# A decoder layer on one core: the cross-attention weights' fold moves behind the self-attention, and the front's rings and queues are arranged anew

## The chip, the cores and the metric

The kernel runs on one core of a Trainium2 chip. The metric is device time in microseconds (us) for one execution of the whole layer; lower is better. Engines are named PE (matmuls), DVE, ACT, POOL and SP (which only issues DMAs and waits); "SPq" marks DMA issues of SP.

## What is computed

Two sequences of 1024 tokens with 256 features, float32. The reference, cut to its core:

```python
x = x + attn(layernorm(x))      # causal, 16 heads of 16, with relative position tables pek, pev
x = x + xattn(layernorm(x), ctx)# 16 heads of 64; ctx is 2 x 77 x 192
x = x + ffn(layernorm(x))       # 8 experts, first choice, capacity 256

# attn
scores = (Q @ K.T + Q @ pek[idx].T) / 4        # idx: clipped distance
out = (softmax(scores) @ V + softmax(scores) @ pev[idx]) @ Wo.T
# xattn
q, k, v = x @ Wq, context @ Wk, context @ Wv
out = softmax(q @ k.T / 8) @ v @ Wo + bo
```

The cross-attention's weights are folded: since `ctx` is small, the kernel forms G = Wq (ctx Wk)^T per head, so that scores are `h2 @ G`, and U = (ctx Wv) Wo per head, so that the output is `weights @ U`.

## The kernel before, in words

**Front.** The 2048 tokens go in `GROUPS` = 4 groups of 512 (`BANK`). For each group DVE normalises (`normalise`), PE transposes into `hT` (`turn_normalised`), and in four parts j = 0 to 3 (numbered u = 4g + j) PE projects half of Q or K, ACT copies to `full` and casts the first bf16 term, DVE subtracts (`rest`), ACT casts the second term, DVE forms the third. The three terms lie in `parts`, a ring of four, and SP stores them to memory as `qparts` and `kparts` (`store_parts`); ACT waits on `s_parts[j]` for the store of the group before. Then PE projects V. POOL loads stacked terms back as `q6` and `k6`, six DMAs each (`load_q`, `load_k`), one for each slot of `Q_SLOTS` and `K_SLOTS`, every one into 16 partitions. Relative scores of the first step (`rel_scores`, `rel_copy`, eight pairs of heads) follow group 2; SP writes them to `rel` in memory (`write_rel`, quads c = 0 to 3, `rel_out` has two halves) and reads them back skewed as `bias` (`read_bias`). POOL writes a border of 4 MB into `rel` at the start.

**The fold.** 34 units, each a few small matmuls on PE into one of two banks and one copy, even units on ACT, odd ones on DVE: six `k` and `v` units (`XKV`), twelve `g`, sixteen `u`. `units_at(g, j)` puts them between the projections of groups 1 to 3. `g` and `u` results go to `staged`, a ring of `STAGED` = 8, and SP stores them to `gmat` and `umat` in memory. SP loads them as `g_sb` and `u_sb` behind the self-attention, with `wo_sb` and the residual `xr`.

**Self-attention.** 16 steps in the order `STEPS`, each 128 queries of 16 heads against the keys up to them. PE, DVE and ACT work through scores, minimum, exponential, transposes and values; the lists `PAIR_AT`, `QUARTER_AT` and `VALUES_AT` fix the order. POOL merges the band and issues later queries and keys.

**Behind it.** `fold_values`, `turn_back`, `finish` of the last two steps; then the output projection in four groups (`turn_o`, `copy_o`, normalisation, `turn_h2`), then the cross-attention by tiles of 128 tokens (`cross_scores`), which waits for G and U, then the experts.

Every engine's order is that of its program; semaphores (`s_...`) tie them. A DMA adds 16 to its semaphore. `used(...)` and `free_bank` name the last reader of a PSUM bank.

## Time and profile before

| | us |
|---|---|
| median of 3 runs | 929.23 (925.25 to 933.56) |
| the profiled execution, its own time | 922.61 |
| its span | 920.9 |
| PE busy | 737.9 (80%) |
| DVE busy | 570.2 (62%) |
| ACT busy | 473.0 (51%) |
| POOL busy | 231.1 (25%) |
| mean granted clock of PE | 0.929 |

The profiled execution is one among several and has its own time; start times in the rows below are counted from the start of its span. The lines of a timeline give start and duration, the engine, the line of the kernel, the operation, what it writes and reads, how often it repeats (x), and in brackets the idle time ahead of it and what ended it.

### The profile page before, as it was taken

How to read it: one execution, taken by the hardware profiler on the slowest of the kernel's cores; microseconds unless marked ns; L12 is line 12 of the kernel's file. 1: busy time of each engine (PE TensorE's matmuls, PEld its weight loads, DVE VectorE, ACT ScalarE, POOL GpSimd, SP SyncE). 2: the span in 40 equal slices, each digit the busy share in tenths (PEclk: the TensorE clock that was granted, in tenths of full speed). 3: DMA queues.
4: the chain of work that ended last, by engine and by line, in shares of the span. 5: the costliest groups of instructions: out<-in, count | busy, mean ns of one | idle time of the engine just before them, and what ended most of it. 6: DMA issues, size and time to landing. Idle time of an engine off the chain costs nothing.

```text
span 920.9 us, 20109 instructions
## 1 busy us (share of the span) xinstructions
PE 737.9 (80%) x7718; PEld 530.6 (58%) x7718; DVE 570.2 (62%) x1544; ACT 473.0 (51%) x1276; POOL 231.1 (25%) x340
## 2 busy tenths in 40 slices
PE   4577076887989979996898999996869999999354
PEld 2364043565666756674676667764647777777343
DVE  5334013877868668884776888873466777776231
ACT  2143033776867757774676777762025565555010
POOL 2104000231140433652334131220240022212233
PEclk9889579999999999997999999999879999999587
DMA  9836957238475696788757544321935001000231
GB/s 283 297 131 131 172 167 256 74 93 241 148 207 176 194 253 188 227 200 215 247 159 241 166 159 153 103 60 26 309 113 217 15 35 45 23 26 24 101 104 66
DMA packets 108702, 139.12 MB, mean 151 GB/s; under 512 B 8396, under 2 KB 98157, under 8 KB 107840
## 3 DMA queue, kind: packets, MB, share of 16 engines
q1 hardware_dynamic: 100208, 115.13, 39.9%
q0 software_dynamic: 8400, 22.71, 10.7%
q8 instruction: 62, 1.02, 0.5%
q14 instruction: 32, 0.26, 0.1%
HBM read 80.63 MB, written 59.66 MB: 152 GB/s over the span
## 4 chain that ended last, share of the span: by engine, by line
PE 52%; DVE 9%; DMA 7%; issue 6%; ACT 5%; POOL 3%; DVEq 0%; POOLq 0%; SPq 0%; ACTq 0%
PE ps L1497 10%; PE ps L1677 8%; PE ps L1643 7%; PE ps L1518 7%; PE ps L1535 6%; PE ps L1486 4%; DMA bias<-rel 3%; ACT prob L866 3%; PE ps L1383 2%; PE ps L1659 2%; PE ps L1548 2%; DMA rel<-rel_out 1%; DVE picked L1096 1%; DVE far L1070 1%; DMA xin<-slots 1%
## 5 line engine op out<-in xcount | busy, mean ns | idle before, releaser
L866 ACT ACTIVATE prob<-ps,low 128x1024 f32<-128x1024 f32 (+7 forms) x256 | 191.1, 756 | 33.1 <-DVE low L1074 32.7
L1497 PE MATMUL ps<-idf,prob 128*128 128x128 f32 x1152 | 175.4, 280 | 5.7 <-DVE pT L1086 3.7
L1497 PEld LDWEIGHTS ps<-idf,prob 128*128 128x128 f32 x1152 | 129.9, 142 | 32.3 <-issue 18.1
L880 ACT COPY bandT<-ps 128x384 f32<-128x384 f32 (+3 forms) x192 | 91.9, 478 | 98.2 <-PE ps L1497 96.8
L1486 PE MATMUL ps<-k,q 96*128 96x512 bf16 (+3 forms) x384 | 105.3, 332 | 19.0 <-ACT prob L866 16.3
L1074 DVE CUSTOM_DVE_ANT_0 ps<-ps,bias,far 128x384 f32<-128x384 f32 x160 | 100.2, 626 | 5.7
L694 POOL TENSOR_SCALAR_AFFINE_SELECT bandT<-bandT 128x512 f32<-128x512 f32 x48 | 30.6, 637 | 289.4 <-PE ps L1518 289.4
L1070 DVE TENSOR_REDUCE far<-ps 128x1 f32<-128x640 f32 (+4 forms) x160 | 88.3, 552 | 20.9 <-PE ps L1486 13.8
L931 ACT ACTIVATE xp<-ps,xlow 128x77 f32<-128x77 f32 x256 | 78.8, 360 | 31.6 <-DVE xlow L1195 31.6
L1086 DVE COPY pT<-ps 128x512 f32<-128x512 f32 (+3 forms) x132 | 72.2, 547 | 32.1 <-PE ps L1497 31.1
L816 ACT COPY rel_out<-ps 128x512 f32<-128x512 f32 (+1 forms) x128 | 72.0, 566 | 16.7 <-PE ps L1383 11.1
L653 POOL DMA_DIRECT2D q<-qparts x96 | 53.5, 564 | 95.8 <-DMA kparts<-parts 78.5
L1535 PE MATMUL ps<-bandT,pvt 128*64 128x64 f32 x1920 | 69.3, 225 | 7.2 <-POOL bandT L697 6.6
L1535 PEld LDWEIGHTS ps<-bandT,pvt 128*64 128x64 f32 x1920 | 60.9, 138 | 22.4 <-POOL bandT L697 9.1
L1643 PE MATMUL ps<-g_sb,h2T 128*128 128x462 f32 (+1 forms) x192 | 71.3, 522 | 0.7 <-issue 0.7
L1677 PE MATMUL ps<-u_sb,xpT 128*128 128x256 f32 (+1 forms) x320 | 71.8, 379 | 0.0
L1677 PEld LDWEIGHTS ps<-u_sb,xpT 128*128 128x128 f32 (+1 forms) x320 | 59.7, 190 | 7.7 <-issue 0.2
L697 POOL TENSOR_TENSOR bandT<-bandT 128x512 f32<-128x512 f32 x48 | 60.9, 1269 | 4.0
L931 ACT ACTIVATION_READ_ACCUMULATOR xp<-ps,xlow 128x1 f32 x256 | 61.7, 241 | 0.0
L1383 PE MATMUL ps<-p,q 96*128 96x256 bf16 (+1 forms) x256 | 48.1, 271 | 11.9 <-DVE picked L1096 8.2
L1643 PEld LDWEIGHTS ps<-g_sb,h2T 128*128 128x128 f32 x192 | 36.1, 195 | 30.1 <-issue 26.8
L1486 PEld LDWEIGHTS ps<-k,q 96*128 96x128 bf16 x384 | 35.2, 100 | 29.5 <-ACT prob L866 23.8
(161 smaller groups left out, 1085.9 us busy)
## 6 DMA issues: line engine op xcount, KB each, us to landing
bias<-rel SPq DMA_DIRECT2D x48, 768.0 KB, 6.0
rel<-rel_out SPq DMA_DIRECT2D x56, 512.0 KB, 4.1
q<-qparts POOLq DMA_DIRECT2D x96, 64.0 KB, 4.0
slots<-blank SPq DMA_DIRECT2D x1, 4112.0 KB, 14.1
xin<-slots SPq DMA_DIRECT2D x8, 514.0 KB, 3.3
rel<-border POOLq DMA_DIRECT2D x1, 4096.0 KB, 21.4
bias<-rel SPq DMA_DIRECT2D x8, 512.0 KB, 4.8
qparts<-parts SPq DMA_DIRECT2D x8, 384.0 KB, 7.8
```

What stands on the lines that cost most here:

```text
L816: nc.scalar.copy(rel_out[:, c % 2, 2 * pos:2 * pos + 2, lo:REL], ps[:, bank_of["pair", st, pair], :].rearrange("p (s j) -> p s j", j=REL)[ ...
L866: nc.scalar.activation(probs_of(n, 0, (i + 1) * P), score(n), ACT.Exp, bias=low[:, h % 4:h % 4 + 1], scale=-1.0).then_inc(s_exp, 1)
L880: ins = nc.scalar.copy(to, ps[:, T_BANK + bank, (a - k0) * P:(z - k0) * P].rearrange("p (k n) -> p k n", n=P))
L931: ins = nc.scalar.activation(xp[:, t % 2, h * NCTX:(h + 1) * NCTX], ps[:, n, at:at + NCTX], ACT.Exp, bias=xlow[:, t % 2, h:h + 1], scale=-1.0,
L1070: nc.vector.tensor_reduce(far[:, h % 2:h % 2 + 1], score(n)[:, 0:w0], AX.X, ALU.min).then_inc(s_far, 1)
L1074: nc.vector.tensor_tensor_reduce(s, s, bias[:, h, BAND - (K - w0):BAND], 1.0, first, ALU.add, ALU.min, low[:, h % 4:h % 4 + 1]).then_inc(s ...
L1086: ins = nc.vector.tensor_copy(to, ps[:, T_BANK, (a - k0) * P:(z - k0) * P].rearrange("p (k n) -> p k n", n=P))
L1486: mm = pe.matmul(score(n)[:, n0:n1], q6[:, st % 3, h, :], k6[:, h, at:at + n1 - n0], start=True, stop=True)
L1497: mm = pe.transpose(ps[:, T_BANK + bank, (kb - k0) * P:(kb - k0 + 1) * P], probs_of(n, kb * P, (kb + 1) * P), idf[:, :])
L1535: mm = pe.matmul(ps[64 * e:64 * e + 64, bank_of["quarter", st, g], a * 64:(a + 1) * 64].rearrange("p (h q) -> p h q", q=4), pvt[:, blk, (P ...
L1643: mm = pe.matmul(ps[:, n, 0:(h1 - h0) * NCTX], h2T[:, kc, t * P:(t + 1) * P], g_sb[:, kc, t // TPB, h0 * NCTX:h1 * NCTX], start=(kc == 0), ...
L1677: mm = pe.matmul(ps[:, 6 + t % 2, 0:D], xpT[0:w, t % 2, c, :], u_sb[0:w, t // TPB, c, :], start=(c == 0), stop=(c == XCH - 1))
```

## The change

The fold leaves the front. Its 34 units are reordered (`k`, `v`, then `u`, then `g`): the first six follow the last step's scores, the sixteen `u` stand between `fold_values`, `values`, `turn_back` and `rel_values` of the last two steps, and three `g` units follow each `turn_o` of the output projection. Context weights are loaded into the place of `k6` (`kx`), `xo_w` and `xq_w` into that of `bias`. `g` results are copied straight to `g_sb`, without `gmat`; `u` results still go through `umat`. All of ACT's copies of `g` units are its own; of the others DVE still has the odd ones.

In the front `parts` is a ring of eight, the identity has its own semaphore, the weights are loaded earlier, the tables' casts stand between the first parts, and ACT makes a small copy at the start. Queries of steps 0 to 2 and the first keys are loaded by SP at fixed places between `store_parts`. The border is written in two halves. The pairs of relative scores stand at (g, j) = (2, 2) to (3, 1) (`REL_AT`). The six slots are in another order, which pairs the same terms, and `p6` is loaded by three DMAs. `zb` and its memset go. The SBUF tensors have other places. `wo_sb`, `bo` and `xr` are loaded during the last step.

```diff
-Q_SLOTS = (0, 0, 1, 1, 0, 2)
-K_SLOTS = (0, 1, 0, 1, 2, 0)
+Q_SLOTS = (0, 0, 0, 1, 1, 2)
+K_SLOTS = (0, 1, 2, 0, 1, 0)
+SLOT_RUNS = ((0, 3), (3, 5), (5, 6))
...
+PARTS = 8
...
-    gmat = nc.dram_tensor("gmat", (P, KC, BATCH, XK), F32)
...
+        parts = sb("parts", [P, PARTS, TERMS, BANK], BF16, early)
...
+        kx = sb("kx", [STACK, HEADS, SEQ // 2], F32, turning)
...
+        XU = len(units)
+        for kc in range(KC):
+
+            units += [("g", kc, range(h, min(h + 6, XH), 2)) for h0 in range(0, XH, 6) for h in (h0, h0 + 1)]
         XUNITS = len(units)
...
+        xq_w, xo_w = bias[:, 0:INNER // P, 0:D], bias[:, INNER // P:2 * INNER // P, 0:D]
...
+        REL_AT = {(2, 2): (0, 1), (2, 3): (2, 3), (3, 0): (4, 5), (3, 1): (6, 7)}
...
+            load_x(0)
+            sp.dma_start(idf[:, :], ident).then_inc(s_id, 16)
+            for n, (dst, src) in enumerate(((wq_sb, wqT), (wk_sb, wkT), (wv_sb, wvT))):
+                sp.dma_start(dst[:, :, :], src.rearrange("(c p) n -> p c n", p=P)).then_inc(s_w, 16)
+                if n == 0:
+                    load_x(1)
...
+            for u in range(2):
+                store_parts(u)
+            sp.wait_ge(s_pkd, 16)
+            for n0, n1 in SLOT_RUNS:
+                sp.dma_start(p6[n0 * HD:n1 * HD, :], pparts.ap()[0:n1 - n0].rearrange("t d j -> (t d) j")).then_inc(s_p6, 16)
+            for u in range(2, 8):
+                store_parts(u)
+            for u in (0, 1, 4, 5):
+                sp.wait_ge(s_parts[u], 16)
+            load_q(sp, 0)
+            store_parts(8)
+            for u in (2, 3, 6, 7):
+                sp.wait_ge(s_parts[u], 16)
+            load_k(sp, 0)
+            store_parts(9)
+            load_q(sp, 1)
+            store_parts(10)
+            write_rel(0, 0)
+            store_parts(11)
+            write_rel(0, 1)
+            store_parts(12)
+            write_rel(0, 2)
+            sp.wait_ge(s_pad[0], 32)
+            read_bias(0, 0)
+            store_parts(13)
+            write_rel(0, 3)
+            for c in range(1, QUADS):
                 read_bias(0, c)
-            for j in range(1, 4):
-                store_parts(GROUPS - 1, j)
+            load_q(sp, 2)
+            for u in range(14, 16):
+                store_parts(u)
+            sp.wait_ge(s_pad[1], 16)
             for st in range(1, LAST + 1):
                 for c in range(QUADS):
...
+            sp.wait_ge(s_s, LAST * HEADS)
+            for n, src in ((0, xwk), (8, xwv)):
+                for c in range(2):
+                    sp.dma_start(kx[:, n + 4 * c:n + 4 * c + 4, 0:D],
+                                 src[c * CTXC:(c + 1) * CTXC, :].rearrange("p (m f) -> p m f", f=D)).then_inc(s_xkv, 16)
+            sp.dma_start(kx[:, 0:2, (BANK + P) // 2:(BANK + P) // 2 + CK], ctxT.rearrange("(c p) n -> p c n", p=CTXC)
+                         ).then_inc(s_xkv, 16)
+            sp.wait_ge(s_min, LAST * HEADS + 1)
+            sp.dma_start(xo_w, xwo.rearrange("(c p) n -> p c n", p=P)).then_inc(s_xo, 16)
             sp.dma_start(wo_sb[:, :, :], woT.rearrange("(c p) n -> p c n", p=P)).then_inc(s_wo, 16)
             sp.dma_start(bo[:, :], xbo.broadcast_to([P, D])).then_inc(s_wo, 16)
-            for g in range(2):
-                sp.dma_start(xr[:, g], x_v[g]).then_inc(s_xr[g], 16)
-            sp.dma_start(g_sb[:, :, :, :], gmat.ap()).then_inc(s_g, 16)
+            sp.wait_ge(s_rv, 4 * LAST + 4)
+            for g in range(GROUPS):
+                sp.dma_start(xr[:, GT * g:GT * (g + 1), :], x_v[g]).then_inc(s_xr[g], 16)
+                if g == 1:
+                    sp.dma_start(xq_w, xwqT.rearrange("(c p) n -> p c n", p=P)).then_inc(s_xq, 16)
+
             whole = XK // P
             for b in range(BATCH):
+                for n in range(XKV + STAGED * b, XKV + STAGED * (b + 1)):
+                    sp.wait_ge(s_xwc[n % 2], n // 2 + 1)
+                    sp.dma_start(*unit_store(n)).then_inc(s_gu[staged_at(n)[0]], 16)
+                for k in range(STAGED):
+                    sp.wait_ge(s_gu[k], 16 * (b + 1))
...
-            for k in range(2):
-                pool.wait_ge(s_parts[k], 16 * 2)
-            load_q(0)
-            load_q(1)
-            for k in range(2, 4):
-                pool.wait_ge(s_parts[k], 16 * 2)
-            load_k(0, 0, len(K_SLOTS))
-            for k in range(4):
-                pool.wait_ge(s_parts[k], 16 * 4)
...
+            act.wait_ge(s_set, 1)
+            nc.scalar.copy(rrec[:, 0:1], half[:, 0:1]).then_inc(s_warm, 1)
...
-                        if u >= 4:
-
-                            act.wait_ge(s_parts[j], 16 * (u // 4))
...
+                        if u >= PARTS:
+
+                            act.wait_ge(s_parts[u % PARTS], 16 * (u // PARTS))
+                        nc.scalar.copy(parts[:, u % PARTS, 0, :], full[:, u % 2, :]).then_inc(s_hi, 1)
...
-            copy_out(LAST)
+            def copy_unit(n):
+
+                act.wait_ge(s_xw, n + 1)
+                if n >= XKV + STAGED and units[n][0] == "u":
+
+                    act.wait_ge(s_gu[staged_at(n)[0]], 16 * staged_at(n)[1])
+                dst, src, scale = unit_copies(n)
+                nc.scalar.activation(dst, src, ACT.Copy, scale=scale).then_inc(s_xwc[n % 2], 1)
+
+            for n in range(0, XU, 2):
+                if n == XKV + 4:
+                    copy_out(LAST)
+                copy_unit(n)
...
+            for n in range(XKV):
+                fold_unit(n)
             fold_values(LAST - 1)
             for half_c in range(2):
                 values(LAST, QUADS - 1, half_c)
+            for n in range(XKV, XKV + 2):
+                fold_unit(n)
             turn_back(LAST - 1)
+            for n in range(XKV + 2, XKV + 4):
+                fold_unit(n)
             for g in range(4):
                 rel_values(LAST, g)
+                fold_unit(XKV + 4 + g)
             fold_values(LAST)
+            for n in range(XKV + 8, XKV + 10):
+                fold_unit(n)
             turn_back(LAST)
+            for n in range(XKV + 10, XU):
+                fold_unit(n)
 
             pe.wait_ge(s_on, TILES + 1)
             pe.wait_ge(s_wo, 32)
@@ -1610,6 +1676,8 @@
                     mm.then_inc(s_h2t[kc], 1)
 
             turn_o(0)
+            for n in g_units(0):
+                fold_unit(n)
...
+                if g + 1 < GROUPS:
+                    for n in g_units(g + 1):
+                        fold_unit(n)
```

In DVE's program the odd units' copies stand in the same way: 1, 3, 5 ahead of `add_folded` of step 14, then one or two each between `finish`, `pick` and `add_folded`.

## Rows read from the trace of the kernel before

**Rows 1.** The page's slices of the span, 23 us each

```profile
PE   4577076887989979996898999996869999999354
...
DMA  9836957238475696788757544321935001000231
```

**Rows 2.** Busy time by stage: start:end, then engines, granted clock, DMA share, GB/s

```profile
0.00:50.00 50.00, 23.28 (x85) 14.97 (x86) 21.32 (x59) 13.14 (x23) 8.09 (x15) 0.89 0.91 296
50.00:112.00 62.00, 33.30 (x161) 22.03 (x159) 18.07 (x37) 15.89 (x29) 11.37 (x20) 0.80 0.67 121
112.00:161.40 49.40, 35.74 (x124) 19.53 (x124) 14.30 (x27) 16.24 (x29) 0.00 (x0) 0.81 0.67 219
630.85:645.70 14.85, 6.04 (x122) 4.02 (x121) 4.97 (x12) 0.85 (x2) 0.00 (x0) 0.91 0.25 63
645.70:682.50 36.80, 26.68 (x128) 22.02 (x129) 23.06 (x66) 4.49 (x8) 14.82 (x13) 0.82 0.54 184
```

**Rows 3.** Timeline of the first group: start us, us, engine, line, operation

```profile
14.82 5.39 PE L1437 MATMUL ps<-hT,wq_sb 128*128 128x512 f32 x8 [1.93 <-DVE hT L1018]
...
18.53 0.60 ACT L835 ACTIVATE full<-ps 128x512 f32<-128x512 f32 x1 [4.33 <-PE ps L1437]
...
22.14 0.69 DVE L1032 TENSOR_TENSOR parts<-rest,parts 128x512 bf16<-128x512 f32 x1
...
29.36 1.98 PE L1437 MATMUL ps<-hT,wq_sb 128*128 128x512 f32 x4 [1.38 <-DVE hT L1018]
```

**Rows 4.** Timeline, first keys' loads: issue on POOL and the longest stall behind them

```profile
82.13 3.33 POOL L661 DMA_DIRECT2D k<-kparts  x6
...
113.87 0.59 ACT L857 ACTIVATE staged<-ps 77x512 f32<-77x512 f32 x1 [22.27 <-DMA gmat<-staged]
```

**Rows 5.** First keys' loads, DMA of the tile k in that stretch

```profile
DMA to landing us min/median/max: 9.5/19.3/27.3
```

**Rows 6.** DMA queues in 87 to 112 us: kind, packets, MB, share

```profile
q0 software_dynamic: 750, 2.68, 84.6%
q1 hardware_dynamic: 1014, 0.86, 19.7%
```

**Rows 7.** Timeline, a copy held by a write of scores' bias, and the first score

```profile
126.84 1.07 ACT L816 COPY rel_out<-ps 128x512 f32<-128x512 f32 x2 [2.00 <-DMA rel<-rel_out]
...
161.45 1.02 PE L1486 MATMUL ps<-k,q 96*128 96x512 bf16 x4 [1.27 <-DVE zb L1056]
```

**Rows 8.** Timeline, units of the fold on PE and a copy

```profile
31.18 3.32 PE L1410 MATMUL ps<-ctx_sb,xk_w 96*128 96x154 f32 x24
...
63.13 1.42 PE L1416 MATMUL ps<-xkT,xq_w 64*128 64x154 f32 x12
...
138.67 1.10 PE L1423 MATMUL ps<-xo_w,xvT 64*77 64x256 f32 x8
...
140.45 0.59 ACT L857 ACTIVATE staged<-ps 77x512 f32<-77x512 f32 x1
```

**Rows 9.** Timeline, last step and what follows it

```profile
611.01 2.28 SPq L564 DMA_DIRECT2D bias<-rel  x2
...
630.85 0.41 PE L1518 MATMUL ps<-bandT,x 128*17 128x128 f32 x8
...
640.11 0.37 SPq L585 DMA_DIRECT2D wo_sb<-in_woT  x1
...
645.68 1.94 PE L1598 MATMUL ps<-idf,x 128*128 128x128 f32 x8 [6.35 <-issue]
```

**Rows 10.** Timeline of the output projection, groups 0 and 1, and the first cross scores

```profile
654.49 1.29 DVE L1166 TENSOR_TENSOR x<-ps,xr 128x512 f32<-128x512 f32 x2 [6.92 <-PE ps L1621]
...
656.43 3.72 PE L1621 MATMUL ps<-wo_sb,oT 128*128 128x256 f32 x16 [1.10 <-DVE oT L1153]
...
660.96 1.28 DVE L1166 TENSOR_TENSOR x<-ps,xr 128x512 f32<-128x512 f32 x2
...
682.52 6.73 PE L1643 MATMUL ps<-g_sb,h2T 128*128 128x462 f32 x12 [0.72 <-issue]
```

More of the change, by code:

```diff
@@ L152, in decoder_layer @@
+        turning.close()
         late = ExitStack()
-        wo_sb = sb("wo_sb", [P, KC, D], F32, late)
-        xr = sb("xr", [P, 2, GT, D], F32, late)
+        xp = sb("xp", [P, 2, XK], F32, late)
+        xpT = sb("xpT", [P, 2, XCH, P], F32, late)
+        tokrow = sb("tokrow", [P, RING, ROWW], F32, late)
+        sb("to_k6_end", [P, 80], F32, late)
+        u_sb = sb("u_sb", [P, BATCH, XCH, D], F32, late)
+        g_sb = sb("g_sb", [P, KC, BATCH, XK], F32, late)
+        sb("to_picked_end", [P, 192], F32, late)
@@ L496, in unit_store @@
                 at = XORDER.index(hs[0]) * NCTX
-                return gmat.ap()[:, kc, :, at:at + len(hs) * NCTX], \
-                    staged[:, staged_at(n)[0], 0:len(hs) * CK].rearrange("p (b n) -> p b n", b=BATCH)
-            _, b_, hs = what
+                dst = g_sb[:, kc, :, at:at + len(hs) * NCTX].rearrange("p b (h k) -> p h b k", k=NCTX)
+                return dst, bank[:, 0:len(hs) * CK].rearrange("p (h b k) -> p h b k", b=BATCH, k=NCTX), 1.0
+            return staged(n), ps[0:NCTX, S_BANK + 2 + n % 2, :].rearrange("p (h f) -> p h f", f=D), 1.0
+        def unit_store(n):
+            _, b_, hs = units[n]
             first, second = XORDER.index(hs[0]), XORDER.index(hs[1])
@@ L894, in _ @@
             for st in range(LAST + 1):
+                if st == 0:
+                    act.wait_ge(s_mid, 4 * GROUPS)
+                    act.wait_ge(s_lo, 4 * GROUPS)
                 if st == 1:
-                    for k in range(4):
-                        act.wait_ge(s_parts[k], 16 * 4)
-                    for k in range(STAGED):
-                        act.wait_ge(s_gu[k], 16 * ((XUNITS - XKV - 1 - k) // STAGED + 1))
+                    for k in range(PARTS):
+                        act.wait_ge(s_parts[k], 16 * 2)
                 for h in range(HEADS):
@@ L1121, in _ @@
             for st in range(LAST + 1):
+                if st == 0:
+                    dve.wait_ge(s_mid, 4 * GROUPS)
+                    dve.wait_ge(s_lo, 4 * GROUPS)
                 if st == 1:
-                    for k in range(4):
-                        dve.wait_ge(s_parts[k], 16 * 4)
-                    for k in range(STAGED):
-                        dve.wait_ge(s_gu[k], 16 * ((XUNITS - XKV - 1 - k) // STAGED + 1))
+                    for k in range(PARTS):
+                        dve.wait_ge(s_parts[k], 16 * 2)
                 for h in range(HEADS):
@@ L1353, in turn_normalised @@
                     mm.then_inc(s_t[kc], 1)
-            BEFORE_REL = sum(len(units_at(g, j)) for g in range(GROUPS - 1) for j in range(4))
             def free_bank(kind, st, at):
@@ L1397, in fold_unit @@
                 if n == XKV:
+                    pe.wait_ge(s_xo, 16)
+                    for k in range(2):
+                        pe.wait_ge(s_xwc[k], XKV // 2)
+                if n == XU:
                     pe.wait_ge(s_xq, 16)
-                    for k in range(2):
-                        pe.wait_ge(s_xwc[k], (XKV + 1 - k) // 2)
-                if what[0] == "u" and units[n - 1][0] == "g":
-                    pe.wait_ge(s_xo, 16)
                 bank = S_BANK + 2 + n % 2
                 if what[0] in "kv":
-                    w = xk_w if what[0] == "k" else xv_w
                     for m in range(what[1], what[2]):
@@ L1439, in _ @@
                     mm.then_inc(s_proj, 1)
[L1440 to L1441 removed]
+                    for pair in REL_AT.get((g, j), ()):
+                        rel_scores(0, pair)
                 if g + 1 < GROUPS:
@@ L1631, in _ @@
                 pe.wait_ge(s_h2tc[kc], GROUPS)
-            pe.wait_ge(s_g, 16)
+            for k in range(2):
+                pe.wait_ge(s_xwc[k], XUNITS // 2)
             pe.wait_ge(s_u, 64)
```

385 lines of the change are left out of this document (179 added, 206 removed).

## The prediction, made before the change was run

> **What bounds the kernel now.** I read the slices of the page first. TensorE is busy over nine tenths of most slices from the eighth on, but three tenths or less in places before that, where the DMA engines stand at nine; the reader is to see that the first 160 us are another kind of time than the rest [rows 1]. The table by stage says it in numbers: of the 161.4 us before the attention PE works 92, DVE 54 and ACT 45, while the DMA engines are 0.91, 0.67 and 0.67 busy, at 296, 121 and 219 GB/s [rows 2]. So no engine's work sets the front; transfers and waits for them do.
>
> The first group's timeline shows what the front would take without them: the projections of group 0 begin at 14.82 and those of group 1 at 29.36, 14.5 us for a group [rows 3]. Four groups and the first score behind them would be over near 15 + 4 x 14.5 = 73 us. The first score comes at 161.45 [rows 7]. The excess is in stalls of which the longest shows a pattern: ACT waits 22.27 us for a staging slot whose store to `gmat` has not landed, and in the same stretch the six loads of the first keys, issued on POOL's queue from 82.13, take up to 27.3 us to land [rows 4, 5]. Of what moved between 87 and 112 us, 2.68 MB were POOL's and only 0.86 MB SP's [rows 6]: that is 107 GB/s for the keys, with the engines called busy all the time.
>
> After the last step's last values at 630.85 comes a second stretch: PE works 6.0 of 14.85 us up to 645.70, and the output projection takes 36.8 us more, until the first cross scores at 682.52 [rows 2, 9, 10]. The chain there alternates between PE and DVE, one group in 6.47 us [rows 10]. This is the place where the change puts the fold.
>
> **Front: what goes.** (1) PE waits for the identity alone before its first transposes, the tables' DVE and ACT work moves behind `hT`, and ACT loads its table early. `hT`'s first copies begin 1.7 us sooner: the projections start near 13.1 instead of 14.82 [rows 3]. (2) The 34 units leave, with PE's waits on their copies, 12 `gmat` and 16 `umat` stores on SP's queue, 3.7 MB of weights ahead of the parts, and half of the 4 MB of border. ACT's and DVE's share of the rhythm was never the limit, so their 34 copies there are worth nothing by themselves; the waits are. (3) The ring of eight: u = 8 to 15 wait only for the stores of u = 0 to 7, which are all ahead of the keys in SP's queue. `parts` is complete 4.3 us after its `full` begins (18.53 to 22.83) [rows 3], so by the rhythm store 1 goes out near 24, store 5 near 36, store 7 near 39. I see no stall on the ring. The three loads of `p6` instead of six, and the other order of slots, I cost at nothing: they are hidden behind these waits, and are worth the five issues at most if they weren't.
>
> **Front: what stands last then.** Groups 1, 2, 3 begin near 27.6, 42 and 57.5 (group 2 carries four pairs of relative scores, a microsecond each with their copies). Step 0's queries go out near 42. The keys can only go out when `s_lo` of u = 8 has come, 42 + 2 + 4.3 = 48.3. On POOL's queue they moved at 107 GB/s; 3.15 MB by this rate are 29 us, so 48.3 becomes 77. Behind them on SP's queue are store 9 (0.4 MB, 1.2 us), step 1's queries (0.4 MB in the same narrow form, 3.7 us), store 10, and `write_rel(0, 0)` (0.5 MB, 1.5 us), which lands near 86. For this write ACT waits: `rel_copy(0, 4)` at (3, 0) needs the half of `rel_out` that it empties. Such a wait is there today, 2.00 us long [rows 7]; it will begin near 61 and last some 25 us. Queued behind it on ACT are `full` and both casts of group 3; PE stands at pair 6 for it and DVE for `s_mid`. After 86 there come two copies (1.1), `write_rel(0, 1)` behind store 11 with pairs 6 and 7, two projections (3.7 at the low clock, which PE will have after the stall, then 2.0), ACT's `full`, and the values with their copy (3.6 and 0.7): some 12.5 us. **The first score comes near 99**; the bias of quad 0, issued near 91, is there by then, and that of quad 3 by 102, before it is asked for. The front gives 161.5 - 99 = 62.5 us.
>
> The Trainium skill, SBUF — State Buffer, section "Door 1: The DMA port swizzle", says that a transfer is as fast as its partitions reach ports, and that sixteen partitions reach four of sixteen, some 109 GB/s; each key load fills sixteen. By this rule 3.15 MB are 29 us, and the trace's 107 GB/s agrees. The Trainium skill, DMA: Bandwidth & Descriptors, section "Issuing engines are not separate DMA queues", says that the engine that issues does not change which DMA engines do the work; no row of this kernel shows these loads from SP.
>
> Bounds: if nothing stalls in the front, the first score comes near 57.5 + 16.5 = 74, a gain of 87. If instead transfers set all of it, 25 MB remain (x 2.1, weights 0.8, border 4.2, `pvt` 2.1, parts 6.3, queries 1.2, keys 3.1, relative scores 2.1, bias 3.1), and at 205 GB/s, the mean of the three stretches weighted by their lengths (14.8 + 7.5 + 10.8 MB in 161.4 us) [rows 2], they take 122 us, a gain of 39.
>
> **Attention.** 161.45 to 630.85 is 469.4 us [rows 7, 9] and I leave it as it is, plus or minus 2: its loads of queries and later keys stay on POOL's queue, and `s_mid`, `s_lo` and `s_parts` have all come by then.
>
> **Behind the attention: what is added.** SP is through with the last bias at 611.01 + 2.28 = 613.3 [rows 9]. It then issues 1.65 MB of context weights, `xo_w`, `wo_sb` and `bo`, all landed by 630 at the 296 GB/s of the first stretch: no wait. On PE the six `k` and `v` units are 64 instructions at 3.32 / 24 = 0.138 us, 8.8 us, and nothing hides them, as the folds and values of the last step are queued behind them. The sixteen `u` units are 64 at 1.10 / 8 = 0.138, 8.8 us [rows 8]; a copy of 0.59 on ACT or about as much on DVE keeps up with them, two banks in turn. PE is idle 14.85 - 6.0 = 8.8 us in the old stretch [rows 2]. Of this 5.6 us, from 640.11 to 645.68, was the wait for `wo_sb` issued only there, which goes; the other 3.2 hide `u` units. With 1 us for bank handovers: 14.8 - 5.6 + 8.8 + 8.8 - 3.2 + 1 = 24.6, so `turn_o(0)` starts 9.8 us later after 630.85 than now. Then PE is warm: the first transposes and projection took 645.68 to 654.49, 8.8 us [rows 9, 10]; at full clock, with three `g` units (16 instructions at 1.42 / 12 = 0.118, 1.9 us [rows 8]) they are some 6.8, 2 us less. In the groups PE has 3.72 for the projection [rows 10], 1.0 each for two turns (half of the cold 1.94 [rows 9], an estimate) and 1.9 of units: 7.7 against today's 6.47, so PE becomes the bound of two cycles, with a copy on ACT ahead of each third unit: 4 us. Sum: 9.8 - 2 + 4 = **12 us later**. What had hidden 27 us of units in the front was idle PE; its cover here is some 5 us. `umat`'s stores follow their copies and its two reloads (2.5 MB) should be in by 672, some 20 us ahead of the first cross scores. The 2.5 MB of `g_sb` come no longer from memory; they were in time, so that is worth nothing here. Bounds: 6 us if the units fill every gap (17.6 + 7.6 us of work, less the 8.8 idle here and the 36.8 - 26.7 = 10.1 idle in the projection [rows 2]); 18 if every unit is added whole, less only the saved 5.6 and 2.
>
> **The sum.** Span 920.9 - 62.5 + 12 = 870.4; the profiled execution took 922.6 for a span of 920.9, so 872.1. The runs' median of 929.2 lies 6.6 above that execution; carried over, 929.2 - 50.5 = **878.7 us**, and I say 878.
>
> **Rivals.** (a) The keys are not narrow for SP, or let the write pass: they need 12 us, as 3.15 MB at some 260 GB/s would, the write lands near 68, the stall is 7 us and the first score comes near 81. Gain 80.5 - 12: 861 us. For it speaks that SP's transfers ran at 296 GB/s in the first stretch [rows 2]; against it, that the 0.86 MB of SP ran beside the keys without making them faster [rows 6]. Without any stall it is 854. (b) The DMA engines bound the front, the first score comes near 115 (25 MB at 217 GB/s), and the tail costs 17: 929.2 - 46.5 + 17 = 900 us. For it speaks a DMA share of 0.91 in the first 50 us [rows 2]; against it, 3.7 MB of weights are gone from just there. (c) **The other side:** the front's 25 MB go at the rate of 50 to 112 us, 121 GB/s [rows 2]. Place: all of SP's queue behind the keys, in narrow form; price: 25 MB take 207 us, 45 more than now, and with 12 behind the attention the time is 986. It decides once the mean rate is below 25 MB / 149 us = 168 GB/s. Only the keys and queries, 4.3 MB, are narrow, so it is unlikely. (d) The change does not do what it says, the front being bound by something that stays: within 1% of 929. The stalls of 22 us on stores that no longer exist speak against it [rows 4].
>
> **Chances and range.** The forecast (868 to 890) 0.52, (a) 0.24, (b) 0.19, (c) 0.03, (d) 0.02. From (a) without a stall and with the cheap tail, 929 - 87 + 8 = 850, to (b), 900: the range is 850 to 900. Faster by over 1% 0.95, within 1% 0.02, slower by over 1% 0.03; one per cent is about what a measurement of this kernel can tell from no change.
>
> **What would show it.** Right: eight ring slots with no wait of ACT on `s_parts`; the six key loads issued on SP near 48 us, the last landing 25 to 30 us later; ACT's one long wait in the front at `rel_copy` for the write of `rel_out`, 20 us and more; first score between 93 and 105; from it to the last values 469 us; six units back to back on PE for 9 us after the last step; groups of the projection 7 to 8 us apart; first cross scores 63 to 64 us after the last values' end instead of 52. Wrong: a first score at 80 or below (keys not narrow), SP's issues blocked for tens of microseconds ahead of the keys (DMA-bound front), or cross scores that wait for `u_sb`.

## The result, and the profile after

The changed kernel takes 873.74 us (869.67 to 879.37, 4 runs) where the kernel before takes 927.72 beside it: a ratio of 0.941 [0.934, 0.948]. The forecast was 878 us. The profiled execution has a span of 867.9 us, 53.0 less than before's 920.9. Of the runs further down, one of before_no_fold's four (887.1 us) was in a slower state, with a lower granted clock of PE, and its median leaves that one out.

The page's slices, 21.7 us each here, with the table by stage under them (columns as in [rows 1, 2]):

```profile
PE   4770797898997999889899999899789999998444
...
DMA  7889926558469677985765532935090110001231
```

```profile
0.00:50.00 50.00, 32.91 (x105) 18.82 (x106) 32.13 (x83) 22.68 (x40) 10.05 (x18) 1.00 0.78 261
50.00:96.00 46.00, 19.79 (x72) 11.64 (x71) 11.11 (x22) 13.81 (x25) 0.00 (x0) 0.74 0.99 178
...
561.80:589.00 27.20, 26.08 (x249) 18.72 (x248) 11.31 (x22) 6.64 (x13) 0.00 (x0) 1.00 0.48 148
589.00:628.10 39.10, 31.54 (x194) 26.81 (x193) 23.97 (x67) 10.82 (x21) 14.88 (x13) 0.96 0.25 80
```

The front is 96 us, not 161 [rows 2]. In its first 50 us PE does 33 us of work where it did 23. The second row is the new front's weak stretch: PE works 20 of 46 us while the DMA engines are busy nearly all of it (0.99). Behind the attention there was 6.0 us of work in 14.85 us [rows 2]; now PE is busy 26.08 of 27.20.

The first projection of each of the four groups in the timeline of PE, against 14.82 and 29.36 for the first two before [rows 3]:

```profile
13.16 2.90 PE L1497 MATMUL ps<-hT,wq_sb 128*128 128x512 f32 x3 [0.77 <-ACT hT L856]
...
29.14 2.41 PE L1497 MATMUL ps<-hT,wq_sb 128*128 128x512 f32 x5 [2.55 <-DVE hT L1056]
...
42.42 3.70 PE L1497 MATMUL ps<-hT,wq_sb 128*128 128x512 f32 x8 [1.82 <-DVE hT L1056]
...
57.82 1.98 PE L1497 MATMUL ps<-hT,wq_sb 128*128 128x512 f32 x4 [1.38 <-DVE hT L1056]
```

SP's queue from the keys on, in the timeline, and the time from issue to landing of the six key loads (before: [rows 4, 5]):

```profile
49.50 3.45 SPq L522 DMA_DIRECT2D k<-kparts  x6
...
53.49 22.85 SPq L514 DMA_DIRECT2D q<-qparts  x6
76.38 2.87 SPq L558 DMA_DIRECT2D kparts<-parts  x1
```

```profile
DMA to landing us min/median/max: 7.6/17.7/27.1
```

The keys go out at 49.50 and the last lands 27.1 us after its issue, near 79.6, as on POOL's queue before (27.3, [rows 5]). The line at 53.49 is one that I had not expected: SP needs 22.85 us to hand over six loads of queries, and is rid of them only at 76.3, when the keys are nearly through. The write of the relative positions stands behind that. What it does to ACT, PE and the first score, in the timeline (before: [rows 7]):

```profile
84.78 1.07 ACT L847 COPY rel_out<-ps 128x512 f32<-128x512 f32 x2 [23.70 <-DMA rel<-rel_out]
...
85.42 1.10 PE L1443 MATMUL ps<-p,q 96*128 96x256 bf16 x4 [23.46 <-ACT rel_out L847]
...
96.02 1.02 PE L1542 MATMUL ps<-k,q 96*128 96x512 bf16 x4 [1.39 <-DVE x L1096]
```

ACT stands still from 61.08 to 84.78 and PE with it, and the first score follows 11.2 us after the stall ends. No copy or cast of ACT waits for a slot of the ring.

Behind the attention PE's timeline reads (before: [rows 9]):

```profile
561.79 0.41 PE L1574 MATMUL ps<-bandT,x 128*17 128x128 f32 x8
562.13 8.64 PE L1469 MATMUL ps<-kx 96*128 96x154 f32 x64
...
571.91 1.10 PE L1482 MATMUL ps<-bias,xvT 64*77 64x256 f32 x8
...
575.46 1.09 PE L1482 MATMUL ps<-bias,xvT 64*77 64x256 f32 x4
...
584.13 1.24 PE L1482 MATMUL ps<-bias,xvT 64*77 64x256 f32 x8
585.89 1.34 PE L1482 MATMUL ps<-bias,xvT 64*77 64x256 f32 x8 [0.53 <-ACT kx L947]
587.66 1.43 PE L1482 MATMUL ps<-bias,xvT 64*77 64x256 f32 x8 [0.43 <-ACT kx L947]
589.02 1.09 PE L1664 MATMUL ps<-idf,x 128*128 128x128 f32 x8
```

And the projection, from the timelines of DVE and of PE (before: [rows 10]):

```profile
596.48 1.29 DVE L1230 TENSOR_TENSOR x<-ps,xr 128x512 f32<-128x512 f32 x2 [6.01 <-PE ps L1689]
603.43 1.29 DVE L1230 TENSOR_TENSOR x<-ps,xr 128x512 f32<-128x512 f32 x2 [0.39 <-PE ps L1689]
611.50 1.29 DVE L1230 TENSOR_TENSOR x<-ps,xr 128x512 f32<-128x512 f32 x2 [1.61 <-PE ps L1689]
619.32 1.29 DVE L1230 TENSOR_TENSOR x<-ps,xr 128x512 f32<-128x512 f32 x2 [1.35 <-PE ps L1689]
```

```profile
628.06 2.65 PE L1715 MATMUL ps<-g_sb,h2T 128*128 128x462 f32 x3 [0.72 <-issue]
```

The ledger of the span, each stage from its own two starts:

| stage | before | after | difference | forecast |
|---|---|---|---|---|
| start to first score | 161.45 | 96.02 | -65.4 | -62.5 |
| first score to last values | 469.4 | 465.8 | -3.6 | 0 |
| last values to first turn of `oTs` | 14.8 | 27.2 | +12.4 | +9.8 |
| to the first cross scores | 36.8 | 39.0 | +2.2 | +2 |
| cross scores to the end | 238.4 | 239.8 | +1.5 | 0 |
| sum | 920.9 | 867.9 | -53.0 | -50.5 |

(The forecast's two terms behind the attention, 11.8 us, went into its sum as 12.)

### The profile page after: what moved, and what is told of

It reads as the page before. It is cut to its first block, busy times and chain, and to the rows that moved or that the text cites. A ratio compares the mean times of both kernels' runs of the same rounds, so it can differ in the third digit from the quotient of the medians.

```text
span 867.9 us, 20088 instructions
## 1 busy us (share of the span) xinstructions
PE 723.2 (83%) x7718; PEld 523.7 (60%) x7718; DVE 566.3 (65%) x1537; ACT 475.8 (55%) x1283; POOL 218.9 (25%) x317
## 3 DMA queue, kind: packets, MB, share of 16 engines
q8 instruction: 62, 1.02, 0.5%
## 4 chain that ended last, share of the span: by engine, by line
PE 60%; DVE 10%; DMA 9%; ACT 8%; issue 6%; SPq 4%; POOL 3%; POOLq 0%; DVEq 0%; ACTq 0%
PE ps L1553 10%; PE ps L1749 8%; PE ps L1715 8%; PE ps L1574 7%; PE ps L1591 6%; PE ps L1542 4%; DMA bias<-rel 4%; ACT prob L895 3%; SPq L514 3%; PE ps L1443 2%; PE ps L1731 2%; DMA rel<-rel_out 2%; PE ps L1689 2%; PE ps L1604 2%; DMA xin<-slots 1%
## 5 line engine op out<-in xcount | busy, mean ns | idle before, releaser
L1114 DVE TENSOR_REDUCE far<-ps 128x1 f32<-128x640 f32 (+4 forms) x160 | 88.2, 551 | 22.6 <-PE ps L1542 14.8
L1591 PEld LDWEIGHTS ps<-bandT,pvt 128*64 128x64 f32 x1920 | 61.3, 138 | 24.3 <-issue 11.2
L1443 PEld LDWEIGHTS ps<-p,q 96*128 96x128 bf16 x256 | 18.2, 97 | 62.9 <-ACT rel_out L847 27.8
L1715 PEld LDWEIGHTS ps<-g_sb,h2T 128*128 128x128 f32 x192 | 36.7, 198 | 30.5 <-issue 27.2
L1542 PEld LDWEIGHTS ps<-k,q 96*128 96x128 bf16 x384 | 35.1, 100 | 30.9 <-ACT prob L895 25.9
```

What stands on the lines that cost most here:

```text
L1114: nc.vector.tensor_reduce(far[:, h % 2:h % 2 + 1], score(n)[:, 0:w0], AX.X, ALU.min).then_inc(s_far, 1)
L1443: mm = pe.matmul(ps[:, bank_of["pair", st, pair], s * REL + lo:(s + 1) * REL], q6[:, st % 3, 2 * pair + s, :], p6[:, lo:REL], start=True, ...
L1542: mm = pe.matmul(score(n)[:, n0:n1], q6[:, st % 3, h, :], k6[:, h, at:at + n1 - n0], start=True, stop=True)
L1591: mm = pe.matmul(ps[64 * e:64 * e + 64, bank_of["quarter", st, g], a * 64:(a + 1) * 64].rearrange("p (h q) -> p h q", q=4), pvt[:, blk, (P ...
L1715: mm = pe.matmul(ps[:, n, 0:(h1 - h0) * NCTX], h2T[:, kc, t * P:(t + 1) * P], g_sb[:, kc, t // TPB, h0 * NCTX:h1 * NCTX], start=(kc == 0), ...
```

## The experiments

The theory was: the fold's leaving gives the front its gain; what is left there is the keys, slow because each load fills sixteen partitions, and through SP's queue they hold the write of the relative positions, ACT, and PE; the ring of eight does nothing; the fold's price behind the attention is PE time that little hides. "Stall" is ACT's wait ahead of `rel_copy(0, 4)`. Medians of the runs, and where the profile of each kernel has its marks:

| kernel | us | ratio to before | first score | stall | score to last values | to cross scores |
|---|---|---|---|---|---|---|
| changed | 873.7 | 0.941 [0.934, 0.948] | 96.0 | 23.7 | 465.8 | 66.3 |
| changed, again | 872.1 | 0.942 [0.938, 0.945] | 98.2 | 25.5 | 468.7 | 66.2 |
| before_no_fold | 874.2 | 0.948 [0.941, 0.956] | 116.4 | 27.7 | 467.1 | 50.6 |
| ring4 | 874.1 | 0.946 [0.942, 0.950] | 96.2 | 24.1 | 466.7 | 66.3 |
| keys_pool | 872.5 | 0.943 [0.939, 0.947] | 94.6 | 21.3 | 470.5 | 66.3 |
| rel_first | 874.3 | 0.944 [0.940, 0.948] | 89.9 | none | 477.2 | 66.3 |
| keys_wide | 862.6 | 0.932 [0.928, 0.936] | 90.5 | 17.6 | 463.3 | 66.3 |
| keys_split | 858.3 | 0.931 [0.925, 0.936] | 82.9 | 5.4 | 468.6 | 66.3 |
| keys_split again | 858.1 | 0.926 [0.923, 0.930] | 83.2 | 5.1 | 472.5 | 66.3 |
| split_ring4 | 857.9 | 0.928 [0.924, 0.933] | 82.6 | 2.7 | 463.6 | 66.3 |
| keys_halves | 859.4 | 0.928 [0.924, 0.932] | 80.3 | below 1 | 471.0 | 66.3 |
| fold_twice | 898.0 | 0.973 [0.967, 0.978] | 97.5 | 25.2 | 467.0 | 92.1 |

**The changed kernel again.** 

> The changed kernel once more, as the anchor of what follows. Expected from its recorded trace: median 868 to 880, first score 95 to 97 us after the start, last values to first cross scores 65 to 68 us. If the 3.6 us that the attention gained belong to the change, first score to last values is again 465 to 467; if they are chance in the order of transfers, it moves by 2 us or more.

It came out at 872.1. The first score lies outside the 95 to 97 us expected, so two profiles of the same kernel show how far its marks wander: 96.0 and 98.2 for the first score, 465.8 and 468.7 for the attention.

**The fold left out of the kernel before.** The loads of `g_sb` and `u_sb` read the expert weights instead of the folded matrices:

```diff
-        XUNITS = len(units)
+        XUNITS = 0
...
-            sp.dma_start(g_sb[:, :, :, :], gmat.ap()).then_inc(s_g, 16)
+            for b in range(BATCH):
+                sp.dma_start(g_sb[:, :, b, :], weT.rearrange("(c p) e f -> p c (e f)", p=P)[:, :, 0:XK]).then_inc(s_g, 16)
```

> The kernel before without the 34 units, their copies and their stores to memory; the weights are still loaded, and G and U are taken from the experts' weights instead, so the fold is left out of the computation. Theory: the units and the stores' waits are the larger part of the front, but the border, the weights and the ring of four stay, with the keys on POOL's queue behind group 1; first score at 100 to 115 instead of 161, nothing changes behind the attention, time 870 to 885. Rival: the order of the queues and the ring made the gain; then the first score stays beyond 130.

The first score moves from 161.45 to 116.40, 45 of the front's 65 us. The timeline has two stalls of ACT left:

```profile
46.82 0.62 ACT L847 CAST parts<-full 128x512 bf16<-128x512 f32 x1 [13.61 <-DMA qparts<-parts]
...
98.99 1.07 ACT L818 COPY rel_out<-ps 128x512 f32<-128x512 f32 x2 [27.69 <-DMA rel<-rel_out]
```

The second is the stall of the changed kernel, 14 us later. The first is a wait on the ring of four, and the kernel before has it too, a little longer:

```profile
47.54 0.62 ACT L845 CAST parts<-full 128x512 bf16<-128x512 f32 x1 [15.57 <-DMA qparts<-parts]
```

It shows when such a ring costs something: while the store behind it is held up on SP's queue. SP issues the first store of the parts at 40.06 in the kernel before and at 39.28 here, but at 25.49 in the changed kernel, where fewer and shorter issues stand ahead of it (two loads of `x` take SP 1.24 us there, and one takes 13.90 us from 8.71 in the kernel before). The other 20 us of the front came with its new order as a whole. By the sizes of the two stalls 13.6 of them are the first one and 4.0 the difference of the second, which is an estimate: no run takes the front's edits one by one, beyond the next.

**A ring of four in the changed kernel.** The waits of SP, DVE, ACT and POOL on `s_parts` change with it:

```diff
-PARTS = 8
+PARTS = 4
```

> The changed kernel with a ring of four parts again, all else as changed. Theory: while the keys stand where they stand the ring of eight is worth nothing, as the first part that would wait for a store behind the keys is u = 13, which stands behind ACT's long wait at rel_copy anyway; first score 95 to 99, median within 1% of 872. Rival: the ring was what took the front's stalls away; ACT waits on s_parts in groups 1 and 2 or beyond rel_copy and the first score comes 5 us or more later.

First score 96.18 against 96.02, 874.1 us: the ring of eight is worth nothing in this order of the queue. ACT's casts of groups 1 and 2 meet no wait on it, so the 13.6 us went with what stands ahead of the stores on SP's queue and not with the larger ring.

**Keys on POOL's queue.**

```diff
-            load_k(sp, 0)
...
+            for u in range(PARTS):
+                pool.wait_ge(s_parts[u], 16)
+            load_k(pool, 0)
```

> First keys' loads on POOL's queue instead of SP's, as soon as eight stores have landed (near 46 us). Theory: sixteen-partition loads hold the DMA engines whichever queue they come from, so the write of the relative scores on SP's queue still lands only near 75 to 80; ACT's wait at rel_copy ends 5 to 9 us sooner, as the keys start 4 us sooner, first score 87 to 92. Rival: only the order within SP's queue holds the write back; then it lands near 57, ACT does not wait, and the first score comes when the keys have landed, 75 to 80.

If the order of SP's queue were the cause, the keys' leaving it would free the write. It frees almost nothing. POOL's and SP's parts of the timeline, the landing of the keys, and ACT:

```profile
47.40 3.50 POOL L522 DMA_DIRECT2D k<-kparts  x6 [0.86 <-DMA kparts<-parts]
```

```profile
52.28 19.01 SPq L514 DMA_DIRECT2D q<-qparts  x6
```

```profile
DMA to landing us min/median/max: 7.2/17.2/26.8
```

The keys take what they took, and SP is held for 19.01 us over the same six query loads although no key stands in its queue. ACT's wait ends 2.2 us sooner, at 82.62, for keys issued 2.1 us sooner, and the first score comes at 94.6, short of the 87 to 92 that my theory expected and far from the rival's 75 to 80. What is shared is not the queue but whatever serves these loads behind it. The kernel before shows the same on SP's queue, while its keys move on POOL's:

```profile
91.46 15.95 SPq L546 DMA_DIRECT2D gmat<-staged  x3
```

**The relative positions ahead of the keys.** The write and the stores up to 11 go before `load_k(sp, 0)` and `load_q(sp, 1)`, which follow `write_rel(0, 1)`:

```diff
-            for u in (2, 3, 6, 7):
-                sp.wait_ge(s_parts[u], 16)
-            load_k(sp, 0)
             store_parts(9)
-            load_q(sp, 1)
...
             write_rel(0, 1)
+            for u in (2, 3, 6, 7):
+                sp.wait_ge(s_parts[u], 16)
+            load_k(sp, 0)
+            load_q(sp, 1)
```

> Stores 9 to 11 and the writes of the first two quads of relative scores stand ahead of the first keys on SP's queue. Theory: ACT's 23.7 us at rel_copy shrink to under 4, group 3 is over near 76, PE then waits for the keys, issued near 57 and landed near 85; first softmax 86 to 92 instead of 98, 7 to 11 us gained. Rival (the stall only moves, the bias of quad 0 now comes behind the keys and the queries): first softmax at 96 or later, nothing gained.

The stall is gone, and the time is the same: the rival came true and the 7 to 11 us of the theory did not. The first score and the first softmax, in the timeline:

```profile
89.88 1.87 PE L1542 MATMUL ps<-k,q 96*128 96x512 bf16 x4 [20.08 <-DMA k<-kparts]
...
99.04 1.11 ACT L895 ACTIVATE prob<-ps,low 128x1024 f32<-128x1024 f32 x1 [29.53 <-DVE low L1118]
```

The first score now waits for the keys themselves, issued at 58 instead of 49.5, and the softmax for a bias that is queued behind keys and queries: 99.04 against 98.29 in the changed kernel. The stall at `rel_copy` was only where the wait showed; the keys' 27 us have to pass somewhere. So neither this order of the queue nor another queue gains anything while the keys move at this rate. Narrow keys cut in two and spread over the queue, as the wide ones are below, were not tried.

**Keys in wide loads.** The columns of the keys' weights are laid out dimension by dimension, so that three loads of 48, 32 and 16 partitions replace six of 16:

```diff
-            for n in range(first, past):
-                src = kparts.ap()[K_SLOTS[n]].rearrange("(h d) n -> d h n", d=HD)
-                eng.dma_start(k6[n * HD:(n + 1) * HD, :, at:at + k1 - k0], src[:, :, k0:k1]).then_inc(s_k[part], 16)
+            for n0, n1 in SLOT_RUNS[first:past]:
+                src = kparts.ap()[0:n1 - n0].rearrange("t (d h) n -> (t d) h n", d=HD)
+                eng.dma_start(k6[n0 * HD:n1 * HD, :, at:at + k1 - k0], src[:, :, k0:k1]).then_inc(s_k[part], 16)
```

> Keys are kept with the features of all heads side by side (columns of the key weights and the bias row laid out so), so that three loads of 48, 32 and 16 partitions take the place of six of 16; bytes and queue are as in the changed kernel. Theory: the partitions that a load fills set its rate; the keys take some 19 us instead of 28, the write behind them lands 8 to 10 us sooner, first score 86 to 89. Rival: the rate comes from the source's rows or the queue, and nothing moves.

The landing of the keys, and ACT's stall in the timeline:

```profile
DMA to landing us min/median/max: 14.8/19.6/22.9
```

```profile
79.23 1.07 ACT L847 COPY rel_out<-ps 128x512 f32<-128x512 f32 x2 [17.55 <-DMA rel<-rel_out]
```

Same bytes and same place in the queue. The last load lands 22.9 us after its issue instead of 27.1, near 74.5 us instead of 79.6, the stall is 6 us shorter, the first score 5.6 us earlier, and the time is 862.6 us against 872.1 in the same comparison. The keys take 24 us and not the 19 that I expected of them, so the first score misses the 86 to 89 as well.

**Wide keys in two places.** On top of the wide loads, the first of the three goes ahead of store 8 and the other two behind `write_rel(0, 1)` and the first bias:

```diff
-            store_parts(8)
...
-            load_k(sp, 0)
-            store_parts(9)
-            load_q(sp, 1)
-            store_parts(10)
+            load_k(sp, 0, 0, 1)
+            for u in range(8, 11):
+                store_parts(u)
...
+            load_k(sp, 0, 1, 3)
+            load_q(sp, 1)
```

> Wide key loads as in the run before, the first of them (48 partitions) right behind the first queries, the other two behind the writes and the first bias of the relative scores, step 1's queries last. Theory: neither ACT's wait at rel_copy (under 5 us now) nor the keys (landed near 76) nor the bias of quad 0 (near 70) is late; first score 76 to 82, first softmax with it, 855 us against 862.6 of the wide loads alone. Rival: the DMA engines are the bound of the whole stretch from 43 us, and what is moved ahead only pushes the rest: first softmax at 90 or later, or a stall in step 0 for the bias of the later quads that eats the gain.

Timeline of SP's queue, of ACT and of PE:

```profile
47.23 0.62 SPq L522 DMA_DIRECT2D k<-kparts  x1
...
67.00 1.25 SPq L522 DMA_DIRECT2D k<-kparts  x2
68.30 6.54 SPq L514 DMA_DIRECT2D q<-qparts  x6
```

```profile
66.61 1.07 ACT L847 COPY rel_out<-ps 128x512 f32<-128x512 f32 x2 [5.36 <-DMA rel<-rel_out]
```

```profile
82.88 1.44 PE L1542 MATMUL ps<-k,q 96*128 96x512 bf16 x3 [5.72 <-DMA k<-kparts]
```

Now the first part of the keys moves while PE and ACT have work, and the rest while group 3 is projected. This kernel takes 858.3 us, 15 less than the changed one, and repeated in another comparison:

> The keys_split kernel once more, as the anchor of this comparison on its chip. Theory: 855 to 862 us, first score at 82 to 85 us, so that the 15 us against the changed kernel stand. Rival (part of the gain was chance of the one chip): over 865 us.

858.1 us. Both runs beat the kernel before and the changed one; in the first profile the score came 0.9 us later than expected, since it still waits 5.72 us for the last keys. Against the wide loads alone the first score is 7.6 us earlier, but the ratios (0.931 and 0.926 against 0.932) overlap, so what the cut in two adds to the time is not settled.

**Split, with the ring of four.** The edit of ring4 on keys_split.

> The keys_split kernel with a ring of four staging parts in place of eight. In the changed kernel ring of four was worth nothing, by the theory because ScalarE then waited some 24 us for the relative positions anyway. With that wait down to 5 us a stall on the ring has less cover. Theory: a store of the ring is landed by 64 us, when the casts reach it, so the ring costs under 3 us here too: first score by 86 us, 855 to 865 us in all. Rival (the ring was hidden by the keys' stall alone): ScalarE or VectorE waits on s_parts over 5 us, first score at 88 us or later, over 863 us.

857.9 us, first score 82.61. There is one wait on the ring now:

```profile
63.21 0.62 ACT L878 CAST parts<-full 128x512 bf16<-128x512 f32 x1 [2.28 <-DMA qparts<-parts]
```

It costs nothing, since the wait for the write that follows is shorter by as much, 2.67 us instead of 5.36. The ring of eight is still worth nothing in the time.

**Split, half of the tokens early.** The keys of tokens 0 to 511 are loaded right after stores 2 and 3:

```diff
+            for u in (2, 3):
+                sp.wait_ge(s_parts[u], 16)
+            load_k(sp, 0, 0, 3, 0)
...
-            load_k(sp, 0, 0, 1)
+            load_k(sp, 0, 0, 1, 1)
```

> The keys_split kernel, with the keys of the first 512 tokens loaded near 33 us, as soon as their two parts are stored, and those of the other 512 where keys_split has them. Theory (what the keys' 3.1 MB take is the time of a narrow transfer, and half of it can lie in the idle stretch of the transfers ahead of 47 us): last key lands 6 to 7 us earlier, but the first scores then wait for the fold's units and queries on TensorE, so the first score comes at 79 to 80 us against 82.9, and the whole at 855 us. Rival (the early half collides with the loads of x and the stores of the parts, which are late by as much): first score no earlier than 82 us, nothing gained or 3 to 5 us lost.

The first score, in PE's timeline, and step 0's queries on SP's queue:

```profile
80.27 1.87 PE L1549 MATMUL ps<-k,q 96*128 96x512 bf16 x4 [2.57 <-DMA k<-kparts]
```

```profile
50.60 2.79 SPq L514 DMA_DIRECT2D q<-qparts  x6
```

The score is 2.6 to 3.0 us earlier, yet step 0's queries go out at 50.6 instead of 43.5, and the runs show 859.4 against 858.1: nothing gained. Each of the two had half of it: the score comes earlier, as the theory has it, and nothing is gained, as the rival has it.

**The fold twice.** Each matmul of a unit is issued twice, the copies once:

```diff
-                    for m in range(what[1], what[2]):
+                    for m in list(range(what[1], what[2])) * 2:
...
-                    for at, h in enumerate(hs):
+                    for at, h in list(enumerate(hs)) * 2:
```

> Every matmul of the 34 units is issued twice on PE, with the same result, copies, waits and loads; PE gets 64 instructions more of each kind. Theory, stage by stage: the k and v units are bare, 8.6 us become 17.2; the sixteen u units fill the ends with PE as the bound, 7 to 9 us more; in the output projection PE is the bound of two of four cycles, 5 to 7.6 us more. In all 21 to 25 us, last values to first cross scores from 66 to about 89. Rival: copies and DVE's chain bound the u and g units, and only the k and v units show, 8 to 12 us in all.

PE's timeline after the last values at 564.51:

```profile
564.85 17.01 PE L1469 MATMUL ps<-kx 96*128 96x154 f32 x128
...
611.83 1.10 PE L1664 MATMUL ps<-idf,x 128*128 128x128 f32 x8
...
656.64 6.44 PE L1715 MATMUL ps<-g_sb,h2T 128*128 128x462 f32 x12 [0.72 <-issue]
```

The second helping adds 20.1 us up to the first turn and 5.8 behind it, 25.9 in all, and 25.9 us in the median (898.0 against 872.1, two comparisons). That is above the 21 to 25 expected: the `k` and `v` units add 8.4 us and the `g` units 5.8, as forecast, but the `u` units 12.0 where I had 7 to 9. None of the added PE work is hidden.

**The loads by themselves.** Six narrow loads as the keys have them, six whose rows lie closer in the source, three wide ones, six into 128 partitions; 3.1 MB a set:

```diff
+            for n in range(6):
+                src = rows.ap()[(0, 1, 2, 0, 1, 0)[n]].rearrange("(h d) n -> d h n", d=16)
+                sp.dma_start(narrow[n * 16:(n + 1) * 16, :, :], src[:, :, 0:W]).then_inc(s[0], 16)
+            sp.wait_ge(s[0], 96)
...
+                src = rows.ap()[(0, 1, 2, 0, 1, 0)[n]].rearrange("(p k) n -> p k n", k=2)
+                sp.dma_start(full[:, 2 * n:2 * n + 2, :], src[:, :, 0:W]).then_inc(s[3], 16)
```

> This kernel leaves the whole layer out: it copies x to the output and, ahead of that, loads rows of 2 KB into four tiles, one set after another, each set waited for before the next, 3.1 MB a set. Tile narrow: six loads, each into 16 partitions, source rows of one partition 64 KB apart as the keys have them. Tile flat: six loads into 16 partitions each, source rows of one partition 4 KB apart. Tile wide: three loads into 48, 32 and 16 partitions. Tile full: six loads into 128 partitions. Theory (the number of partitions that a load writes sets its rate): narrow and flat each 27 to 29 us, 107 to 115 GB/s; wide 19 to 24 us; full 8 to 12 us. Rival (the pitch of the source rows, or their size, sets it): flat clearly faster than narrow, or full no faster than 20 us.

SP's timeline (each set starts when the one before has landed), and the landing of the three wide loads:

```profile
18.89 3.44 SPq L88 DMA_DIRECT2D narrow<-rows  x6
48.48 3.87 SPq L93 DMA_DIRECT2D flat<-rows  x6
78.50 1.91 SPq L97 DMA_DIRECT2D wide<-rows  x3
102.60 3.87 SPq L101 DMA_DIRECT2D full<-rows  x6
```

```profile
DMA to landing us min/median/max: 14.7/19.5/22.8
```

Narrow 29.6 us, flat 30.0, wide 24.1, full at most 13, as the span ends at 115.3: 106, 105, 131 and about 250 GB/s. Each set is at the slow end of the range that I gave it or a little beyond, but they stand in the theory's order. The pitch of the rows in memory makes no difference, and neither does anything else of this kernel, since nothing else runs. Which partitions a load fills sets its rate. Their number alone does not, as the rates of three stretches show: narrow loads, the first wide load (partitions 0 to 47) and the second (48 to 79); start:end, then POOL, granted clock, DMA share and GB/s:

```profile
20.00:47.00 27.00, 0.00 (x0) 1.00 1.06 116
81.00:92.00 11.00, 0.00 (x0) 1.00 1.08 134
94.00:97.00 3.00, 0.00 (x0) 1.00 1.07 216
```

The load of 48 partitions is hardly faster than those of 16, and the one of 32 is nearly twice as fast as either.

## Why the prediction was right, and where it was not

**The front.** Right in size and in what bounds it, though not in every step of the path. Keys issued near 48.3: 49.50. Their 3.15 MB by 107 GB/s, through at 77: they were near 79.6, and alone, in the probe, they take 29.6 us. ACT held from 61 to 86: 61.08 to 84.78. 12.5 us of work behind it: 11.2. First score 99: 96.02, and 98.2 in the other profile. The groups begin at 13.16, 29.14, 42.42 and 57.82 for 13.1, 27.6, 42 and 57.5. The Trainium skill, SBUF — State Buffer, section "Door 1: The DMA port swizzle", gives 109 GB/s for sixteen partitions; the probe's 106 agrees. By its map of partitions onto ports the first wide load puts two slots on four of its eight ports, 9.6 us, and the other two one slot on each, 4.8 us apiece; one after the other that is an estimate of 19 us, and the runs have 24. The difference lies in the first load, which took 14.7 us in the probe.

**Missed within the front.** I let the items behind the keys be queued and served in turn, 1.2, 3.7 and 1.5 us. SP could not even issue them: 22.85 us over six query loads. The trace of the kernel before had lines to learn it from that I passed over, SP's 15.95 us over three stores to `gmat` while the keys moved, and 13.90 us over one load of `x`. The end came out alike, as the write waits for the keys in either picture, and that is luck: keys_pool shows that the picture was wrong, as SP stands nearly as long (19.01 us) with the keys on another queue.

**The ring.** "I see no stall on the ring" held, and more: nor does a ring of four stall in ring4, and in split_ring4 it stalls for 2.28 us that cost nothing. The forecast called the 22.27 us on `gmat` the longest stall and left the 15.57 us on the ring of four unnamed; before_no_fold still has 13.6 of them, so it was not the fold that made them.

**The attention.** Forecast 469.4 plus or minus 2, measured 465.8: outside. The runs do not support a cause. It was 468.7 in the second profile of the same kernel, 467.1 in before_no_fold, and 463.3 to 472.5 in the others whose first score did not come ahead of its bias, though of these only the kernels with wide keys change anything there, the form of the later keys' loads. The term's bounds were too narrow for single profiles; 2 us should have been 4 or more.

**Behind the attention.** The term that was mis-sized. I gave the last values to the first turn 9.8 us more, and it was 12.4. Of the 27.23 us, the six `k` and `v` units take 8.57 (8.8 forecast), the step's own folds and turns 6.5 (6.0), and the sixteen `u` units 12.2 for 64 instructions, where I had 8.8 and 1 for handovers. The excess has two parts. The larger one is four units that stand alone between `rel_values`: the row at 575.46 is one of them, and its four instructions hold PE for 1.02 us (the next operation starts at 576.48), as long as the eight of two neighbouring units at 571.91 (the next starts at 572.94). Four such units are some 4.1 us where I had 2.2. I priced a unit at half of such a pair, and that holds only for a pair. In the kernel neighbouring units read different halves of the rows (`rows`, heads of one parity); fold_twice points the same way, with 1.88 us for the eight instructions of a doubled single unit and 2.81 for the sixteen of a doubled pair, but no run takes this apart. The smaller part is in the rows at 584.13, 585.89 and 587.66: eight instructions are 1.1 us, but the next pair starts 1.77 us later, 0.53 of it waiting for ACT's copy of a bank. Two banks in turn do not hide a copy of 0.59 or 0.69 us behind the other unit's 0.55; over the three pairs that is 1.6 us, against the 1 allowed. The warm start gave 1.35 us of the 2 forecast, and the other groups cost 3.55 of the 4: cycles of 6.95, 8.07 and 7.82 us against 7.7. So 14.6 us, not 12, and the first cross scores 66.3 us after the last values, not 63 to 64; the bounds of 6 and 18 hold it. No cross score waits for `u_sb`, and `g_sb` from the chip costs nothing.

**The sum.** Front 2.9 and attention 3.6 better than forecast, tail 2.6 and the rest 1.5 worse: 867.9 for 870.4 in span. The attention's part is chance as far as the runs can tell; without it the span would have been 1 us above the forecast. In the medians, whose two kernels ran side by side, the step is -54.0 for -50.5.

**The rivals.** (a), keys faster on SP: refuted by the 27.1 us and by keys_pool. (b), a front bound by all its transfers: the first score came at 96 and not at 115. The DMA engines are indeed busy nearly all of 50 to 96 us, but at a rate that the form of the loads sets: the same bytes with wide keys bring the first score 5.6 us sooner. (c) and (d) did not come.

## What to carry to other kernels

Look at which partitions a transfer fills before asking which queue it stands in: two orders of the same queue and another queue left 872 to 874 us as it was, a layout that lets three wide loads replace six narrow ones gave 863, and with these loads in two places it was 858. A stall shows where the queue happens to stand; to move it is not to remove it, as rel_first shows. Work taken from a stretch in which PE idles and put into one in which it does not is paid there: 25 us of units, by the forecast's prices, made the stretch 14.6 us longer, and what covered the rest was mainly the wait for `wo_sb` (5.6 us) and gaps of PE that were there already. Price such a unit as it will stand in the program: one alone cost what two neighbours cost, and a wait for the copy of its bank can follow it.

## What the hardware showed that I had not expected

SP's issue of six small query loads (0.4 MB) took 22.85 us behind 3.1 MB of narrow keys, and 19.01 us with the keys on POOL's queue; alone, six narrow loads of 3.1 MB were issued in 3.44 us, and behind the wide keys of keys_split the queries took 6.54. In the kernel before, SP took 15.95 us over three stores while narrow keys moved on POOL's queue.

In the probe the three loads into 48, 32 and 16 partitions ran at 131 GB/s as a set, only a quarter above the narrow 106, and loads into 128 partitions gave about 250. Within the set the load into partitions 0 to 47 moved 134 GB/s and the one into 48 to 79 moved 216, where narrow loads moved 116 by the same count. Other ranges I did not measure.
